# Input-weight splits moved from ScalarE and GpSimd to VectorE, and a transpose moved into the first key/value matmuls

## The chip, the cores and the metric

One NeuronCore of one Trainium2 chip runs the kernel. The metric is the device time of one execution in microseconds (us). The engines are TensorE (PE: matmuls, and PEld: its weight loads), VectorE (DVE), ScalarE (ACT), GpSimd (POOL) and SyncE (SP), which issues most DMAs. Each runs its own instructions in order; semaphores tie them together.

## The reference

`x` is 1024 tokens by 256 features. Attention is linear: keys are normalised and multiplied by values, and the sum over all tokens is one vector A.

```python
mod = (silu(c) @ wmod)                         # sa, ca, ga, sb, cb, gb, 256 each
h = layernorm(x) * (1 + ca) + sa
Q, K, V = split(h @ W_in.T + b_in)             # 256 features each
Q, K = rope(Q, 128), rope(K, 128)
A = sum over tokens of (K / max(|K|, 1e-12)) * V
x = x + ga * ((A * Q) @ W_out.T + b_out + h)
h = layernorm(x) * (1 + cb) + sb
w1, w2, w3 = ternary(w1), ternary(w2), ternary(w3)
x = x + gb * ((sigmoid(h @ w1.T) * (h @ w2.T)) @ w3.T)
```

`ga` and `gb` are first pushed away from zero, to a size of at least 0.25. The +X of the attention is the modulated `h`.

## The kernel before

The 1024 tokens are 8 tiles of 128, handled as 4 pairs (pair i is tiles 2i and 2i+1). Everything below the number 0 as first argument is the first layer norm and the attention, 1 is the second layer norm and the FFN.

For each pair: `norm_stats` on VectorE (lines 407 to 419), `inv_std` on GpSimd (683 to 690), `norm_apply` on VectorE for pairs 0 and 1 (421) and on ScalarE for pairs 2 and 3 (286), `turn` on TensorE (768, four transposes into PSUM), `modulate` on ScalarE (274, writes `hm`), `split_hm` on VectorE (429, `hm` into a high part `hm_hi` rounded to fp32r and the rest `hm_lo`). `kv_tiles` (780) then forms keys and values of one tile in one PSUM bank with seven matmuls of 512 columns: `hm_hi` by `w_hi` (two), `hm_lo` by `w_hi` (two), `hm_hi` by `w_lo` (two), and one of ones by the two bias rows in `brow_r`. For that the weights too are split in two: `w_hi` on ScalarE (296, key and value columns) and on VectorE (552, query columns), `w_lo = w_in - w_hi` on GpSimd (697 to 702, 732). The bias sits twice in `brow`, rows 0 and 32. ScalarE rounds it into `brow_r` (301), and GpSimd puts the remainder in row 32 (705).

TensorE starts with 11 matmuls of ones (`WARM_UP`, 849), computes the first modulation columns (852), turns pair 0, runs `KEEP_WARM` more matmuls of ones (854), turns pair 1 (855), and then does `kv_tiles(0, 1)` (856). After that: the gate columns (859), `gamma(0)` (860, the size of w1, from ScalarE's `abs_sums(0)`), `turn(0, 2)`, `kv_tiles(2)`, `turn(0, 3)` and so on. `kv_tiles(0, 1)` goes through both tiles term by term: eight matmuls with `w_hi`, then four with `w_lo` and two of the bias.

ScalarE's order around this is `w_hi` (296), `modulate(0, 0)`, `brow_r`, `modulate(0, 1)`, `abs_sums(0)`, `norm_apply(0, 2)`, `norm_apply(0, 3)`, `modulate(0, 2)`, and then tile by tile a copy of the keys and values out of PSUM (328) with a sum of squares (332). VectorE's order is written out in lines 461 to 487 and 544 to 604: after the four `norm_stats` and the gate (478 to 488) comes `split_hm(0, 2)`, then per pair `rope_k`, `norm_guard`, `times_v`, `sum_kv`. It ends with `wa` (603), on which all `y` matmuls of TensorE wait (932). After them TensorE runs the FFN, `up` (946) and the down projection (1002, 1009).

The loads are issued by SyncE in the order of lines 231 to 250: x tiles 0 and 1, the first modulation weights, x tiles 2 and 3, the key and value weights, x tiles 4 to 7, and the rest. ScalarE issues five small ones (262 to 271).

Of the kernel before, what the change touches and what calls it, by code (L numbers as in the profile page):

```python
# [22 lines left out]
F32 = mybir.dt.float32  # L23
# [15 lines left out]
PAIRS = TILES // 2  # L39
N = S // NH  # L40
WARM_UP = 11
KEEP_WARM = 4
EPS = 1e-5
MIN_NORM = 1e-12
QUANT_EPS = 1e-8
# [4 lines left out]
def adaln_block(nc, x_in, w_in_t, b_in, b_q_cols, w_out_t, b_out_cols, w1_t, w2_t, w3_t, c_cols, wmod,  # L50
# [3 lines left out]
    with ctx:  # L54
# [171 lines left out]
        @block.sync  # L226
        def _(sp):
            xv = x_in.rearrange("(p t) d -> p t d", t=TILES)
            wv = w_in_t.rearrange("(k p) n -> p k n", p=P)
            wmv = wmod.rearrange("(k p) n -> p k n", p=P)  # L230
            sp.dma_start(x[:, 0:2, :], xv[:, 0:2, :]).then_inc(x_loaded[0], 16)
            sp.dma_start(wm[:, :, 0:GA * D], wmv[:, :, 0:GA * D]).then_inc(wm_a_loaded, 16)
            sp.dma_start(x[:, 2:4, :], xv[:, 2:4, :]).then_inc(x_loaded[1], 16)
            sp.dma_start(w_in[:, :, 0:2 * D], wv[:, :, 0:2 * D]).then_inc(w_kv_loaded, 16)
            sp.dma_start(x[:, 4:8, :], xv[:, 4:8, :]).then_inc(x_loaded[2], 16)
            sp.dma_start(wm[:, :, GA * D:SB * D], wmv[:, :, GA * D:SB * D]).then_inc(wm_ga_loaded, 16)
            sp.dma_start(w1[:, :, :], w1_t.rearrange("(k p) n -> p k n", p=P)).then_inc(ffn_loaded[0], 16)
# [22 lines left out]
        def _(act):  # L260

            act.dma_start(c[:, :], c_cols).then_inc(c_loaded, 16)
            act.dma_start(ident[:, :], ident_in).then_inc(ident_loaded, 16)
            nc.scalar.preload_act_table(ACT.Sigmoid)
            act.wait_ge(c_loaded, 16)
            nc.scalar.activation(sig_c[:, :], c[:, :], ACT.Sigmoid).then_inc(sig_c_ready, 1)
            act.wait_ge(brow_zeroed, 1)
            for r in (0, 32):
                act.dma_start(brow[r:r + 1, :], b_in[:, 0:2 * D]).then_inc(brow_loaded, 16)
            act.dma_start(bq[:, :], b_q_cols).then_inc(bcol_loaded, 16)  # L270
            act.dma_start(bo[:, :], b_out_cols).then_inc(bcol_loaded, 16)

# [19 lines left out]
                    nc.scalar.activation(xn[:, t, :], src[:, t, :], ACT.Identity, bias=neg_mean_rstd[:, layer, t:t + 1],  # L292
                                         scale=rstd[:, layer, t:t + 1]).then_inc(xn_ready, 1)

            act.wait_ge(w_kv_loaded, 16)
            nc.scalar.activation(w_hi[:, :, 0:2 * D], w_in[:, :, 0:2 * D], ACT.Identity).then_inc(w_hi_ready, 1)

            act.wait_ge(mod_a_ready, 2)
            modulate(0, 0)
            act.wait_ge(brow_loaded, 32)  # L300
            nc.scalar.activation(brow_r[:, :], brow[:, :], ACT.Identity).then_inc(brow_hi_ready, 1)
            modulate(0, 1)

            def spread_rows(i, src, r):
# [94 lines left out]
        def _(dve):  # L399
# [58 lines left out]
            def misc_cols(v0, v1):  # L458
                return misc[:, MOD0 + v0 * KC:MOD0 + v1 * KC]
# [2 lines left out]
            norm_stats(0, 0)  # L462
            dve.wait_ge(sig_c_ready, 1)
            nc.vector.tensor_tensor(silu_c[:, :], c[:, :], sig_c[:, :], ALU.mult).then_inc(silu_ready, 1)  # L464
            norm_apply(0, 0)
            dve.wait_ge(x_loaded[1], 16)
            norm_stats(0, 1)
            dve.wait_ge(mod_summed, 1)
            nc.vector.tensor_scalar(scale1[:, :], misc_cols(CA, GA), 1.0, None, ALU.add).then_inc(mod_a_ready, 1)
            nc.vector.tensor_copy(mod[:, SA, :], misc_cols(SA, CA)).then_inc(mod_a_ready, 1)  # L470
            norm_apply(0, 1)
            split_hm(0, 0)
            dve.wait_ge(x_loaded[2], 16)
            norm_stats(0, 2)
            split_hm(0, 1)
# [73 lines left out]
            rope_k(0)  # L549
            norm_guard(0)  # L550
            dve.wait_ge(w_q_loaded, 16)
            nc.vector.tensor_copy(w_hi[:, :, 2 * D:], w_in[:, :, 2 * D:]).then_inc(w_hi_ready, 1)
            split_hm(0, 3)
            times_v(0)
            sum_kv(0)
            quantise(0, 0, 1)
# [120 lines left out]
        def _(pool):  # L677
# [16 lines left out]
            inv_std(0, 1)  # L694


            def w_lo_part(n, cs):
                pool.wait_ge(w_hi_ready, n)
                nc.gpsimd.tensor_tensor(w_lo[:, :, cs], w_in[:, :, cs], w_hi[:, :, cs].bitcast(F32), ALU.subtract
                                        ).then_inc(w_lo_ready, 1)  # L700

            w_lo_part(1, slice(0, 2 * D))
            pool.wait_ge(brow_hi_ready, 1)
            pool.wait_ge(w_lo_ready, 1)
            nc.gpsimd.tensor_tensor(brow_r[32:33, :], brow[32:33, :], brow_r[32:33, :].bitcast(F32), ALU.subtract
                                    ).then_inc(brow_lo_ready, 1)
            pool.wait_ge(brow_lo_ready, 1)
            inv_std(0, 2)
            inv_std(0, 3)

# [18 lines left out]

            rope_k_sum(0)  # L730
            inv_norm(0)
            w_lo_part(2, slice(2 * D, 3 * D))
            rope_k_sum(1)
            inv_norm(1)
            rope_k_sum(2)
# [23 lines left out]
        def _(pe):  # L759
# [17 lines left out]
                last.then_inc(turned, 1)  # L777


            def kv_tiles(*tiles):  # L780
                def term(t, x_part, w_part, first=False):
                    for k in range(KC):
                        nc.tensor.matmul(kv_bank[t][:, :], x_part[:, k, t * P:(t + 1) * P], w_part[:, k, 0:2 * D],  # L783
# [10 lines left out]
                for t in tiles:  # L794
                    pe.wait_ge(hm_lo_ready, t // 2 + 1)
                    term(t, hm_lo, w_hi)
                for t in tiles:
                    pe.wait_ge(w_lo_ready, 1)
                    term(t, hm_hi, w_lo)
                    pe.wait_ge(brow_lo_ready, 1)  # L800
                    nc.tensor.matmul(kv_bank[t][:, :], ones_r[:, 0:P], brow_r[:, :], start=False, stop=True
# [50 lines left out]
            mod_columns(SA, GA)  # L852
            turn(0, 0, first=True)
            keep_warm(bank[6], KEEP_WARM)
            turn(0, 1)
            kv_tiles(0, 1)
            pe.wait_ge(wm_ga_loaded, 16)
            pe.wait_ge(mod_a_ready, 2)
            mod_columns(GA, SB)
# [22 lines left out]
            def q_part(h, m, done):  # L882
                cs = slice(2 * D + m * P, 2 * D + (m + 1) * P)
                terms = [(w_hi, hm_hi), (w_hi, hm_lo), (w_lo, hm_hi)]
                for i, (w, t) in enumerate(terms):
                    if i == 2:
                        pe.wait_ge(w_lo_ready, 2)
                    for k in range(KC):
                        last = nc.tensor.matmul(q_bank[h][m][:, :], w[:, k, cs], t[:, k, cols(h)],
                                                start=(i == 0 and k == 0), stop=(i == 2 and k == KC - 1))  # L890
# [167 lines left out]
```

## Time and profile before

| | |
|---|---|
| median of 3 runs | 94.31 us (94.1 to 94.64) |
| the profiled execution | 95.11 us |
| its span in the trace | 93.2 us |
| TensorE matmul, busy | 84.6 us (91%) |
| VectorE, busy | 73.2 us (79%) |
| ScalarE, busy | 50.1 us (54%) |
| GpSimd, busy | 27.0 us (29%) |

The span is what the trace covers; 1.9 us of the profiled execution lie around it. "Idle before" is the time an engine stood still just ahead of an instruction, with what ended it. A granted clock of 1.00 is TensorE at 2.4 GHz, 0.50 is 1.2 GHz. A busy share says only that an engine had something to do: which engine sets the end has to be read from the chain that ended last, which follows each wait back to what released it.

### The profile page before, as it was taken

Reading aid. Unit: us, or ns where it says so; the run is one execution under the profiler, and the core shown is the slowest. Engines: PE = TensorE matmul, PEld = TensorE weight load, DVE = VectorE, ACT = ScalarE, POOL = GpSimd, SP = SyncE. Lnnn points to the kernel's source line nnn. Section 1 sums busy time; section 2 is a strip of 40 time slices with the busy share of each in tenths; the row PEclk is TensorE's granted clock in tenths of the full one; section 3 lists DMA queues with packets and bytes.
Section 4 is the critical chain, followed back from the end, with each engine's and each line's share of the span. In section 5 each row is a group of like instructions: output and inputs, shape, how many; then the busy total and the mean of one; then the engine's idle time right before and its main releaser. Section 6 shows DMA issues by size and latency. Waiting matters only on the chain.

```text
span 93.2 us, 1407 instructions
## 1 busy us (share of the span) xinstructions
PE 84.6 (91%) x461; PEld 70.9 (76%) x461; DVE 73.2 (79%) x183; ACT 50.1 (54%) x97; POOL 27.0 (29%) x39
## 2 busy tenths in 40 slices
PE   3969829999999998997999999999999999999960
PEld 3749428798888885684977979998888888999950
DVE  4057699907999889999974387995999999998660
ACT  2200827657999995954854044087997557710000
POOL 3021793330391616761343300056500000000000
PEclk9998555599999999999999999999999999999999
DMA  1699999999300000000000000000000000002341
GB/s 42 151 346 386 380 392 387 406 402 353 107 7 0 0 0 4 0 0 0 7 0 0 0 0 0 0 0 0 0 0 7 0 0 4 0 0 113 120 165 60
DMA packets 5307, 8.95 MB, mean 96 GB/s; under 512 B 818, under 2 KB 2738, under 8 KB 5300
## 3 DMA queue, kind: packets, MB, share of 16 engines
q1 hardware_dynamic: 4720, 8.78, 26.3%
q10 hardware_dynamic: 580, 0.07, 0.5%
q8 instruction: 4, 0.07, 0.3%
q14 instruction: 3, 0.02, 0.1%
HBM read 7.81 MB, written 1.05 MB: 95 GB/s over the span
## 4 chain that ended last, share of the span: by engine, by line
PE 58%; DVE 23%; DMA 7%; issue 3%; POOL 3%; ACT 1%; SPq 1%; DVEq 0%; POOLq 0%
PE bank L960 22%; PE bank L927 7%; DMA x<-x_in 7%; PE bank L1002 6%; PE bank L1009 5%; PE bank L783 5%; PE bank L923 5%; PE bank L775 4%; DVE xn L426 3%; DVE kv L526 2%; DVE ssq_min L520 2%; PE bank L916 2%; DVE ks L512 2%; DVE kv_sum L541 1%; DVE gate_size L447 1%
## 5 line engine op out<-in xcount | busy, mean ns | idle before, releaser
L960 PE MATMUL bank<-hm_hi,w12q 128*128 128x512 f32 (+1 forms) x52 | 14.8, 366 | 0.0
L960 PE MATMUL bank<-hm_lo,w12q 128*128 128x512 f32 (+1 forms) x52 | 14.4, 359 | 0.0
L281 ACT ACTIVATE hm<-bank,mod,scale 128x256 f32<-128x256 f32 x16 | 8.1, 561 | 8.2 <-PE bank L775 4.8
L686 POOL TENSOR_TENSOR rstd<-var_eps,minus_half 128x2 f32<-128x2 f32 x8 | 5.6, 698 | 21.9 <-DVE neg_mean L418 21.9
L1002 PE MATMUL bank<-w3q,hid_hi 128*128 128x256 f32 x48 | 10.7, 283 | 0.0
L960 PEld LDWEIGHTS bank<-hm_lo,w12q 128*128 128x128 f32 x52 | 9.2, 188 | 1.6
L960 PEld LDWEIGHTS bank<-hm_hi,w12q 128*128 128x128 f32 x52 | 9.0, 188 | 1.4
L1009 PE MATMUL bank<-w3q,hid_lo 128*128 128x256 f32 x40 | 9.9, 283 | 0.0
L386 ACT ACTIVATE sig<-bank 128x512 f32<-128x512 f32 (+1 forms) x12 | 7.1, 593 | 5.1 <-PE bank L960 5.1
L411 DVE BATCH_NORM_STATS2 stats<-x 128x6 f32<-128x256 f32 x16 | 6.0, 416 | 3.6 <-DMA x<-x_in 3.5
L1002 PEld LDWEIGHTS bank<-w3q,hid_hi 128*128 128x128 f32 x48 | 8.7, 192 | 0.0
L379 ACT ACTIVATE hid_hi<-hid 128x512 fp32r<-128x512 f32 (+1 forms) x12 | 7.6, 631 | 2.0 <-DVE hid L642 1.9
L642 DVE TENSOR_TENSOR hid<-bank,sig 128x512 f32<-128x512 f32 (+1 forms) x12 | 8.2, 687 | 0.1
L927 PE MATMUL bank<-wa,q 128*128 128x256 f32 x32 | 8.2, 380 | 0.0
L845 PE MATMUL bank<-ones_r 128*128 128x512 f32 x15 | 6.6, 612 | 1.5 <-POOL ones_r L680 1.5
L1009 PEld LDWEIGHTS bank<-w3q,hid_lo 128*128 128x128 f32 x40 | 7.7, 192 | 0.0
L775 PE MATMUL bank<-ident,xn 128*128 128x128 f32 x32 | 5.7, 308 | 2.2 <-DVE xn L426 2.2
L763 PEld LDWEIGHTS bank<-silu_c,wm 128*128 128x128 f32 x48 | 6.0, 191 | 1.5 <-DVE silu_c L464 1.1
L775 PEld LDWEIGHTS bank<-ident,xn 128*128 128x128 f32 x32 | 4.3, 159 | 3.4 <-DVE xn L426 2.9
L649 DVE TENSOR_TENSOR hid_lo<-hid,hid_hi 128x512 fp32r<-128x512 f32 x9 | 6.7, 744 | 0.0
L717 POOL TENSOR_TENSOR kr<-kc,ks 128x256 f32<-128x256 f32 x4 | 3.4, 858 | 10.7 <-DVE ks L512 10.7
L292 ACT ACTIVATE xn<-x,neg_mean_rstd,rstd 128x256 f32<-128x256 f32 x8 | 4.4, 592 | 4.0 <-POOL neg_mean_rstd L689 4.0
(107 smaller groups left out, 185.7 us busy)
## 6 DMA issues: line engine op xcount, KB each, us to landing
w<-w_t SPq DMA_DIRECT2D x2, 704.0 KB, 10.9
wm<-wmod SPq DMA_DIRECT2D x1, 768.0 KB, 12.3
out<-x SPq DMA_DIRECT2D x3, 256.0 KB, 2.1
w<-w_t SPq DMA_DIRECT2D x1, 640.0 KB, 12.0
x<-x_in SPq DMA_DIRECT2D x2, 256.0 KB, 5.5
wm<-wmod SPq DMA_DIRECT2D x1, 512.0 KB, 5.5
w_in<-w_in_t SPq DMA_DIRECT2D x1, 512.0 KB, 7.5
x<-x_in SPq DMA_DIRECT2D x1, 512.0 KB, 8.4
```

The costliest lines, as they stand in the source:

```text
L281: nc.scalar.activation(hm[:, k, pair_cols(i)], turn_bank[layer][i][:, k * 2 * P:(k + 1) * 2 * P], ACT.Identity, bias=mod[:, shift_c, k:k + ...
L379: nc.scalar.activation(hid_hi[r, j, cols(h)], hid[r, n % 3, :], ACT.Identity).then_inc(hid_hi_ready, 1)
L386: nc.scalar.activation(sig[r, n % 3, :], up_bank[n % 3][0][r, :], ACT.Sigmoid).then_inc(sig_ready, 1)
L411: nc.vector.bn_stats(stats[:, layer, t, :], src[:, t, :]).then_inc(stats_ready, 1)
L642: nc.vector.tensor_tensor(hid[r, n % 3, :], src, sig[r, n % 3, :], ALU.mult).then_inc(hid_ready, 1)
L649: nc.vector.tensor_tensor(lo, hid[r, n % 3, :], hid_hi[r, j, cols(h)].bitcast(F32), ALU.subtract).then_inc(hid_lo_ready, 1)
L775: last = nc.tensor.transpose(turn_bank[layer][i][:, at:at + P], xn[:, 2 * i + e, k * P:(k + 1) * P], ident[:, :])
L845: nc.tensor.matmul(dst[:, :], ones_r[:, 0:P], ones_r[:, :], start=True, stop=True)
L927: last = nc.tensor.matmul(y_bank[i][:, e * D:(e + 1) * D], q[:, k, t * P:(t + 1) * P], wa[:, k, :], start=False, stop=(e == 1 and k == KC ...
L960: last = nc.tensor.matmul(up_bank[n % 3][m][:, cs], w12q[:, k, c0[m]:c0[m] + P], t[:, k, h * N + cs.start:h * N + cs.stop], start=(i == 0 ...
L1002: last = nc.tensor.matmul(down_bank[t][:, 0:D], hid_hi[:, j, t * P:(t + 1) * P], w3q[:, j, :], start=(j == 0), stop=(j == FULL))
L1009: nc.tensor.matmul(down_bank[t][:, 0:D], hid_lo[:, j, t * P:(t + 1) * P], w3q[:, j, :], start=False, stop=False)
```

## The change

High and low parts of the key and value weights, and the low parts of the query weights and of the bias row, are formed on VectorE. The low parts are formed one k half at a time. The bias rows are loaded ahead of the identity matrix on ScalarE's queue, and rounded ahead of everything but the sigmoid of c. SyncE issues the key and value weights ahead of x tiles 2 and 3. VectorE's statistics of pair 1 come behind the first weight parts, and `split_hm(0, 0)` comes ahead of `norm_apply(0, 1)`. TensorE turns pair 1 behind the eight `w_hi` matmuls of `kv_tiles(0, 1)`, and runs five instead of four matmuls of ones.

```diff
-KEEP_WARM = 4
+KEEP_WARM = 5
@@ SyncE
+            sp.dma_start(w_in[:, :, 0:2 * D], wv[:, :, 0:2 * D]).then_inc(w_kv_loaded, 16)
             sp.dma_start(x[:, 2:4, :], xv[:, 2:4, :]).then_inc(x_loaded[1], 16)
-            sp.dma_start(w_in[:, :, 0:2 * D], wv[:, :, 0:2 * D]).then_inc(w_kv_loaded, 16)
@@ ScalarE
             act.dma_start(c[:, :], c_cols).then_inc(c_loaded, 16)
+            act.wait_ge(brow_zeroed, 1)
+            for r in (0, 32):
+                act.dma_start(brow[r:r + 1, :], b_in[:, 0:2 * D]).then_inc(brow_loaded, 16)
             act.dma_start(ident[:, :], ident_in).then_inc(ident_loaded, 16)
             nc.scalar.preload_act_table(ACT.Sigmoid)
             act.wait_ge(c_loaded, 16)
             nc.scalar.activation(sig_c[:, :], c[:, :], ACT.Sigmoid).then_inc(sig_c_ready, 1)
-            act.wait_ge(brow_zeroed, 1)
-            for r in (0, 32):
-                act.dma_start(brow[r:r + 1, :], b_in[:, 0:2 * D]).then_inc(brow_loaded, 16)
+            act.wait_ge(brow_loaded, 32)
+            nc.scalar.activation(brow_r[:, :], brow[:, :], ACT.Identity).then_inc(brow_hi_ready, 1)
...
-            act.wait_ge(w_kv_loaded, 16)
-            nc.scalar.activation(w_hi[:, :, 0:2 * D], w_in[:, :, 0:2 * D], ACT.Identity).then_inc(w_hi_ready, 1)
             act.wait_ge(mod_a_ready, 2)
             modulate(0, 0)
-            act.wait_ge(brow_loaded, 32)
-            nc.scalar.activation(brow_r[:, :], brow[:, :], ACT.Identity).then_inc(brow_hi_ready, 1)
             modulate(0, 1)
@@ VectorE
             nc.vector.tensor_tensor(silu_c[:, :], c[:, :], sig_c[:, :], ALU.mult).then_inc(silu_ready, 1)
+            dve.wait_ge(brow_hi_ready, 1)
+            nc.vector.tensor_tensor(brow_r[32:33, :], brow[32:33, :], brow_r[32:33, :].bitcast(F32), ALU.subtract
+                                    ).then_inc(brow_lo_ready, 1)
             norm_apply(0, 0)
-            dve.wait_ge(x_loaded[1], 16)
-            norm_stats(0, 1)
+            def w_hi_part(cs):
+                nc.vector.tensor_copy(w_hi[:, :, cs], w_in[:, :, cs]).then_inc(w_hi_ready, 1)
+            def w_lo_part(k, cs, n):
+                dve.wait_ge(w_hi_ready, n)
+                nc.vector.tensor_tensor(w_lo[:, k, cs], w_in[:, k, cs], w_hi[:, k, cs].bitcast(F32), ALU.subtract
+                                        ).then_inc(w_lo_ready, 1)
+            dve.wait_ge(w_kv_loaded, 16)
+            w_hi_part(slice(0, 2 * D))
             dve.wait_ge(mod_summed, 1)
             nc.vector.tensor_scalar(scale1[:, :], misc_cols(CA, GA), 1.0, None, ALU.add).then_inc(mod_a_ready, 1)
             nc.vector.tensor_copy(mod[:, SA, :], misc_cols(SA, CA)).then_inc(mod_a_ready, 1)
+            w_lo_part(0, slice(0, 2 * D), 1)
+            dve.wait_ge(x_loaded[1], 16)
+            norm_stats(0, 1)
+            split_hm(0, 0)
             norm_apply(0, 1)
-            split_hm(0, 0)
+            w_lo_part(1, slice(0, 2 * D), 1)
...
-            nc.vector.tensor_copy(w_hi[:, :, 2 * D:], w_in[:, :, 2 * D:]).then_inc(w_hi_ready, 1)
+            w_hi_part(slice(2 * D, 3 * D))
             split_hm(0, 3)
+            for k in range(KC):
+                w_lo_part(k, slice(2 * D, 3 * D), 2)
             times_v(0)
@@ GpSimd
-            def w_lo_part(n, cs):
-                pool.wait_ge(w_hi_ready, n)
-                nc.gpsimd.tensor_tensor(w_lo[:, :, cs], w_in[:, :, cs], w_hi[:, :, cs].bitcast(F32), ALU.subtract
-                                        ).then_inc(w_lo_ready, 1)
-            w_lo_part(1, slice(0, 2 * D))
-            pool.wait_ge(brow_hi_ready, 1)
-            pool.wait_ge(w_lo_ready, 1)
-            nc.gpsimd.tensor_tensor(brow_r[32:33, :], brow[32:33, :], brow_r[32:33, :].bitcast(F32), ALU.subtract
-                                    ).then_inc(brow_lo_ready, 1)
-            pool.wait_ge(brow_lo_ready, 1)
...
-            w_lo_part(2, slice(2 * D, 3 * D))
@@ TensorE
-            def kv_tiles(*tiles):
+            def kv_tiles(*tiles, turn_next=None):
...
                     term(t, hm_lo, w_hi)
+                if turn_next is not None:
+                    turn(0, turn_next)
                 for t in tiles:
-                    pe.wait_ge(w_lo_ready, 1)
+                    pe.wait_ge(w_lo_ready, KC)
                     term(t, hm_hi, w_lo)
...
-            turn(0, 1)
-            kv_tiles(0, 1)
+            kv_tiles(0, 1, turn_next=1)
...
-                        pe.wait_ge(w_lo_ready, 2)
+                        pe.wait_ge(w_lo_ready, 2 * KC)
```

## Rows read from the trace of the kernel before

**Rows 1.** The page's chain that ended last, shares of the span by engine.
```profile
PE 58%; DVE 23%; DMA 7%; issue 3%; POOL 3%; ACT 1%; SPq 1%; DVEq 0%; POOLq 0%
```

**Rows 2.** The chain in order of time: start us, duration us, engine and line.
```profile
21.41 1.03 ACT hm L281 x2
22.47 0.44 DVE hm_hi L433
...
43.65 0.50 PE bank L916
```

**Rows 3.** Timeline, TensorE, 9 to 21 us: start, duration, instruction, [idle before, releaser].
```profile
9.18 2.06 PE L845 MATMUL bank<-ones_r 128*128 128x512 f32 x4
...
13.39 1.11 PE L775 MATMUL bank<-ident,xn 128*128 128x128 f32 x4 [2.15 <-DVE xn L426]
...
14.16 2.05 PE L783 MATMUL bank<-w_hi,hm_hi 128*128 128x512 f32 x4
...
16.01 1.91 PE L783 MATMUL bank<-w_hi,hm_lo 128*128 128x512 f32 x4
...
20.74 0.64 PE L775 MATMUL bank<-ident,xn 128*128 128x128 f32 x4
```

**Rows 4.** Timeline, VectorE and GpSimd, where both work, 10 to 29 us.
```profile
10.44 2.89 DVE L426 TENSOR_SCALAR xn<-x,meanvar,rstd 128x256 f32<-128x256 f32 x2 [0.68 <-POOL rstd L686]
...
10.84 2.35 POOL L699 TENSOR_TENSOR w_lo<-w_in,w_hi 128x1024 fp32r<-128x1024 f32 x1 [0.16 <-ACT w_hi L296]
...
13.33 1.47 POOL L705 TENSOR_TENSOR brow_r<-brow,brow_r 1x512 fp32r<-1x512 f32 x1
...
13.71 1.64 DVE L437 TENSOR_TENSOR hm_lo<-hm,hm_hi 128x512 fp32r<-128x512 f32 x1
...
24.73 0.42 DVE L514 TENSOR_TENSOR kv<-kv_in 128x256 f32<-128x256 f32 x1
...
26.63 1.69 POOL L699 TENSOR_TENSOR w_lo<-w_in,w_hi 128x512 fp32r<-128x512 f32 x1
...
27.08 1.52 DVE L526 TENSOR_TENSOR kv<-kr,kv_in 128x256 f32<-128x256 f32 x1
```

**Rows 5.** Timeline, ScalarE, VectorE and GpSimd, 15 to 20 us.
```profile
15.27 0.74 DVE L411 BATCH_NORM_STATS2 stats<-x 128x6 f32<-128x256 f32 x2
15.46 1.38 ACT L314 ACTIVATE size_a<-w 128x1408 f32<-128x1408 f32 x1
...
16.41 0.42 DVE L433 CAST hm_hi<-hm 128x512 fp32r<-128x512 f32 x1
16.64 0.73 POOL L686 TENSOR_TENSOR rstd<-var_eps,minus_half 128x2 f32<-128x2 f32 x1 [1.84 <-DVE neg_mean L418]
...
16.86 0.69 DVE L437 TENSOR_TENSOR hm_lo<-hm,hm_hi 128x512 fp32r<-128x512 f32 x1
...
19.79 1.09 ACT L292 ACTIVATE xn<-x,neg_mean_rstd,rstd 128x256 f32<-128x256 f32 x2 [1.01 <-POOL neg_mean_rstd L689]
```

**Rows 6.** Stretches: PE, PEld, DVE, ACT, POOL busy, granted clock, DMA share, GB/s.
```profile
8.50:9.00 0.50, 0.50 (x6) 0.50 (x6) 0.50 (x2) 0.00 (x0) 0.00 (x0) 0.80 1.04 416
...
18.50:19.00 0.50, 0.50 (x3) 0.33 (x2) 0.20 (x2) 0.28 (x1) 0.22 (x1) 0.50 1.02 403
```

**Rows 7.** Timeline, what waited for the first loads, 7 to 11 us.
```profile
7.14 0.74 DVE L426 TENSOR_SCALAR xn<-x,meanvar,rstd 128x256 f32<-128x256 f32 x2 [0.82 <-POOL rstd L686]
...
8.39 0.75 DVE L411 BATCH_NORM_STATS2 stats<-x 128x6 f32<-128x256 f32 x2 [0.51 <-DMA x<-x_in]
...
9.70 1.06 ACT L296 ACTIVATE w_hi<-w_in 128x1024 fp32r<-128x1024 f32 x1 [4.30 <-DMA w_in<-w_in_t]
```

**Rows 8.** DMA issues of ScalarE's queue: KB each, median us to landing.
```profile
ident<-ident_in ACTq DMA_DIRECT2D x1, 64.0 KB, 5.3
...
c<-c_cols ACTq DMA_DIRECT2D x1, 1.0 KB, 4.4
bq<-b_q_cols ACTq DMA_DIRECT2D x1, 1.0 KB, 5.6
```

## The prediction

> **What bounds the kernel now.** I read the chain that ended last first: TensorE has 58% of it and VectorE 23% [rows 1]. In order of time it has three stretches. Up to 21.4 us it is mostly TensorE. At 21.41 ScalarE's `modulate(0, 2)` ends TensorE's hold, and from 22.47, where VectorE splits pair 2, the chain stays on VectorE (with two short steps over GpSimd) until `wa`. At 43.65 it goes to TensorE and stays there to the down projection [rows 2]. The last stretch has no part of the change and no gap. So the time of this change is the shift of one moment, 43.65, and that is the sum of two numbers: how much earlier or later `split_hm(0, 2)` starts (now 22.47), and how much shorter or longer VectorE's work from there on becomes.
>
> Next I read the timeline between 9 and 20 us, where the change lies. TensorE ends its four matmuls of ones at 11.24 (9.18 + 2.06), stands idle for 2.15 us for `xn` of pair 1, turns it at 13.39 and begins the key and value matmuls at 14.16 [rows 3]. The reason for the wait is in the rows of the two other engines: `xn` of pair 1 took VectorE 2.89 us, two instructions that take 0.74 for pair 0 [rows 4, 7], and they end as GpSimd's 2.35 us `w_lo` ends. `hm_lo` beside GpSimd's 1.47 us bias remainder took 1.64, against 0.69 for pair 1. `times_v(0)` beside the second `w_lo` took 1.52, and an instruction of that shape takes 0.42 [rows 4, 5]. The third view is the clock: it fell inside the stretch 8.50 to 9.00 (mean 0.80), behind the one-column matmuls of the modulation, and was still 0.50, the 1.2 GHz level, at 18.50 to 19.00 [rows 6]. After that it is 1.00. So nearly all of `kv_tiles(0, 1)` ran at half clock, four matmuls in 1.85 us (14.16 to 16.01) [rows 3].
>
> **The bias rows.** ScalarE issues two loads of 2 KB before the identity, about 1 us of issuing that pushes the identity and the table load back by as much. `c` landed 4.4 us after its issue, the identity after 5.3, `bq` after 5.6 [rows 8]. With issue near 1.4 the bias lands at 5.8 to 7.0; the rounding costs ScalarE some 0.6 and the remainder VectorE 0.69 at most (it has the length of the `hm_lo` row, on one partition). VectorE idles for 0.82 us ahead of 7.14 [rows 7], so an early landing is hidden there, and a late one eats the idle time up to the arrival of the key weights: landing + 0.6 + 0.7 + 0.7 (`xn`) stays under 9.2 up to a landing at 7.2. Cost zero, at most 0.5 if it landed at 7.7. The identity lands near 7.5 (2.2 + 5.3), before it is used at 8.6: nothing, and pair 0 has 0.8 us in reserve anyway, by the next part.
>
> **Key weights ahead of x tiles 2 and 3.** Now x tiles 2 and 3 land at 8.39 and the key weights at about 9.65 (ScalarE waited for them until 9.70) [rows 7]. In the other order the weights, twice as large, land between 8.4 and 9.65, and x at 9.65. I take 9.2: x, a quarter of a megabyte, comes behind them and takes 0.4 to 0.7 us of the queue at the 400 GB/s or so that it moves [rows 6].
>
> **VectorE up to the first key matmul.** From 9.2: the cast of 1024 elements, twice the 0.42 of 512 [rows 5], 0.8; the two tiny mod copies 0.15; `w_lo` of one half, 0.69 like `hm_lo`; `norm_stats(0, 1)` 1.14 (15.27 to 16.41) [rows 5]; the cast `hm_hi` 0.42. Sum 9.2 + 0.05 + 0.8 + 0.15 + 0.69 + 1.14 + 0.42 = 12.45 for the first key matmul, against 14.16: 1.7 earlier. ScalarE's `hm` of pair 0 is done by 11.2, hence the reserve. Then `hm_lo` to 13.1, `xn` of pair 1 to 13.85, the second `w_lo` half to 14.5, `norm_stats(0, 2)` to 15.7. All are in time for TensorE. ScalarE loses its `w_hi` of 1.06 [rows 7], which costs nothing now either.
>
> Here a row decides what an overlap costs. In the new order `hm_hi` and `hm_lo` of pair 0 lie beside GpSimd's `rstd` of pair 1. Before, `hm_lo` of pair 1 (16.86) lay beside the `rstd` of 16.64 to 17.37 and took 0.69, as much as anywhere else [rows 5]. So I add nothing. The Trainium skill (SBUF — State Buffer, Who interferes with whom) says that a VectorE instruction with two SBUF inputs and a GpSimd instruction that reads SBUF exclude each other for a whole instruction. By that rule the start would be up to 0.7 later and the sum up to 0.7 higher; the trace agrees for the large GpSimd instructions and not for this tiny one.
>
> **The turn in the middle.** This is what speaks against the change. Before, pair 1 was turned first, so ScalarE had modulated it and began `abs_sums(0)` at 15.46 [rows 5]. Now `turn(0, 1)` stands behind eight matmuls. Let T be the end of `modulate(0, 1)`. All at 1.2 GHz: 12.45 + 1.85 + 1.7 (the 1.91 of the second four less their overlap) + 1.11 for the turn + 0.04 + 1.02 = 18.2. At 2.4 GHz from the start: 12.45 + 0.95 + 0.85 + 0.64 + 1.06 = 15.95, with the 0.64 of the turn at 20.74 [rows 3]. What hangs on T: `split_hm(0, 1)`, behind it `norm_stats(0, 3)`, then GpSimd's `rstd`, then `xn` of pair 3 on ScalarE, which stands ahead of `modulate(0, 2)`. Before, from the start of that split (16.41) to the start of that `xn` (19.79) it was 3.38, and `xn` took 1.09 [rows 5]. So `split_hm(0, 2)` starts at T + 0.04 + 3.38 + 1.09 + 0.04 + 1.03 + 0.04 = T + 5.6. It has its place on the chain from T = 16.9 on. `abs_sums(0)` and `norm_apply(0, 2)` fit in between.
>
> Where is T? The clock came back some 19.0 - 14.16 = 4.9 us after the key matmuls had begun, 5.6 after the turn. The same wait from 12.45 gives 17.3, and T = 18.2. But TensorE's pause ahead of them shrinks from 2.15 us to 0.7 (the fifth matmul of ones ends near 11.7), which speaks for an earlier return; back at about 15.6, T is 17.5. I take 17.65. `split_hm(0, 2)` then starts at 23.25, 0.8 **later** than before, though the key matmuls began 1.7 earlier. TensorE isn't late there: the six matmuls left, 1.3 to 2.6 us behind the turn, and the gate columns (about 0.8) end by 20.2, and `modulate(0, 2)` can't begin before T + 4.5 = 22.2 anyway.
>
> **The query weights.** Two `w_lo` halves of 128x256 are added between the split of pair 3 and `times_v(0)`: twice 0.42, of which 0.08 each overlaps, 0.7. `times_v(0)` loses its stall, 1.52 to 0.42, 1.1 [rows 4]. Net -0.4. GpSimd has nothing urgent there. Pipelines behind it move along: `rope_k`, `sum_kv` and TensorE's short stop for the modulation columns all wait for VectorE. If `times_v(0)` kept its stall, +1.1.
>
> **The sum.** +0.8 - 0.4 = +0.4 against the profiled execution, 95.11 to 95.5, the span 93.2 to 93.6. Taken over to the median of the runs, 0.8 lower than the profiled one: 94.31 + 0.4 = 94.7. This case's own range comes from T (17.3 to 18.2) and the landing (8.4 to 9.65): 94.2 to 95.3.
>
> **The rivals.**
> *The clock is back when the key matmuls begin.* Five matmuls of ones instead of four and a pause a third as long; against it speaks that the four, 2.06 us dense, didn't raise it. T = 15.95, the split of pair 2 at 21.55, -0.9, and -0.4 on top: -1.3, 93.0.
> *The bias row or the key weights come late.* VectorE waits for both in order, ahead of `xn` of pair 0 and of all its work. From a landing of the bias beyond 7.2 or of the weights beyond 9.2, each 0.1 us is 0.1 us of T. A bias landing at 7.7 adds 0.5: +0.4 + 0.5 = +0.9, 95.2; with TensorE at 1.2 GHz somewhat longer, 95.4. The DMA engines' full load (a share of 1.04, 416 GB/s) [rows 6] speaks for it, the early issue against it.
> *The later turn costs nothing.* If ScalarE's and VectorE's pieces of pair 3 had slack that I don't see, only the query part remains: -0.4, 93.9.
>
> **How the numbers follow.** My forecast 0.48, the fast clock 0.30, late loads 0.10, the free turn 0.12. A measurement tells 0.5% (0.47 us) from no change. The forecast's range lies across that bound: 0.28 within, 0.20 slower. The fast clock is faster; late loads slower; of the free turn 0.08 within and 0.04 faster. So faster 0.34, same 0.36, slower 0.30. The likeliest case alone has 94.2 to 95.3; since cases of both signs hold the chance, the range reaches from the fast clock, 92.9, to the late loads, 95.4.
>
> **What would show it.** The first key matmul at 12.2 to 12.8 (else the part on VectorE is wrong); no `xn` or `times_v` above 0.5 us (else the stall isn't GpSimd's); `modulate(0, 1)` ending at 17.3 to 18.2 and `split_hm(0, 2)` 5.6 later, with VectorE idle for over 1 us ahead of it and TensorE idle ahead of `turn(0, 2)`; the granted clock at 0.50 when the key matmuls start. If it is 1.00 there, the first rival holds. The prediction is wrong if that clock is wrong, or if the bound of the stretch to 43.65 isn't VectorE.

## The result, and the profile after

| | before | after |
|---|---|---|
| median of 20 runs each | 94.34 us | 93.49 us |
| lowest and highest | 94.1 to 95.02 | 92.83 to 95.05 |
| the profiled execution | 95.11 us | 94.64 us |
| its span | 93.2 us | 92.7 us |
| VectorE, busy | 73.2 us | 72.1 us |
| GpSimd, busy | 27.0 us | 21.8 us |

The change made the kernel a little faster. Of its 20 runs, 12 took 92.8 to 93.9 us and 8, the profiled one among them, took 94.6 to 95.1, and the ratio to the kernel before, 0.9873 (95% interval 0.9849 to 0.9897), leaves these 8 out. That ratio alone would give 1.2 us; by all runs the medians are 0.85 us apart and the means 0.59 (94.44 and 93.85). The forecast was 94.7, a little slower; the range, 92.9 to 95.4, holds the result, but its direction is wrong.

The chain that ended last, from the page after, answers to [rows 1]:

```profile
PE 60%; DVE 21%; DMA 6%; issue 4%; ACT 3%; POOL 3%; SPq 0%; DVEq 0%; POOLq 0%
```

The same chain in order of time (start, duration, what), from `modulate(0, 1)` to the first `y` matmul, answers to [rows 2]:

```profile
15.94 1.04 ACT hm L283 x2
17.00 0.44 DVE hm_hi L430
...
19.39 0.70 POOL rstd L701
...
20.38 1.10 ACT xn L294 x2
21.48 0.92 ACT hm L283 x2
22.43 0.44 DVE hm_hi L430
...
43.18 0.50 PE bank L920
```

`split_hm(0, 2)` starts at 22.43 against 22.47, the first `y` matmul at 43.18 against 43.65. From there to the end it is 49.5 us in both, so the whole difference of this pair of executions, 0.47 us, is there. But another engine holds 22.43: before it was TensorE's `turn(0, 2)`, now it is ScalarE and VectorE behind `modulate(0, 1)`, as the prediction said.

TensorE and ScalarE in the timeline after (start, duration, instruction), answering to [rows 3] and [rows 5], and two stretches with the granted clock third from the right, answering to [rows 6]:

```profile
9.89 2.48 PE L850 MATMUL bank<-ones_r 128*128 128x512 f32 x5
...
12.18 1.91 PE L786 MATMUL bank<-w_hi,hm_hi 128*128 128x512 f32 x4
...
13.88 1.59 PE L786 MATMUL bank<-w_hi,hm_lo 128*128 128x512 f32 x4
...
15.31 0.60 PE L778 MATMUL bank<-ident,xn 128*128 128x128 f32 x4
...
15.94 1.03 ACT L283 ACTIVATE hm<-bank,mod,scale 128x256 f32<-128x256 f32 x2 [4.57 <-PE bank L778]
```

```profile
8.00:8.50 0.50, 0.50 (x5) 0.50 (x5) 0.50 (x3) 0.00 (x0) 0.00 (x0) 0.63 1.00 398
...
14.50:15.00 0.50, 0.50 (x3) 0.40 (x2) 0.44 (x4) 0.00 (x0) 0.00 (x0) 0.54 1.11 398
```

The matmuls of ones (9.89 to 12.37) run straight into the key matmuls at 12.18. There is no pause at all. The clock fell inside 8.00 to 8.50 and came back just before 15.00, while the last of the eight `w_hi` matmuls ran. So the turn took 0.60 and started at 15.31.

VectorE after, answering to [rows 4] and [rows 7]:

```profile
8.36 0.69 DVE L468 CAST w_hi<-w_in 128x1024 fp32r<-128x1024 f32 x1
...
9.47 0.68 DVE L472 TENSOR_TENSOR w_lo<-w_in,w_hi 128x512 fp32r<-128x512 f32 x1
...
11.38 0.69 POOL L701 TENSOR_TENSOR rstd<-var_eps,minus_half 128x2 f32<-128x2 f32 x1 [3.65 <-DVE neg_mean L415]
11.41 0.45 DVE L430 CAST hm_hi<-hm 128x512 fp32r<-128x512 f32 x1
...
11.89 0.69 DVE L434 TENSOR_TENSOR hm_lo<-hm,hm_hi 128x512 fp32r<-128x512 f32 x1
...
12.15 0.48 POOL L704 TENSOR_TENSOR neg_mean_rstd<-neg_mean,rstd 128x2 f32<-128x2 f32 x1
...
12.50 0.73 DVE L423 TENSOR_SCALAR xn<-x,meanvar,rstd 128x256 f32<-128x256 f32 x2
```

```profile
27.04 0.76 DVE L472 TENSOR_TENSOR w_lo<-w_in,w_hi 128x256 fp32r<-128x256 f32 x2
27.71 0.42 DVE L539 TENSOR_TENSOR kv<-kr,kv_in 128x256 f32<-128x256 f32 x1
```

`w_hi` starts at 8.36, without a wait. The two `xn` of pair 1 take 0.73, against 2.89. `hm_lo` of pair 0 takes 0.69, against 1.64, though GpSimd's `rstd` (until 12.07) and its next product (from 12.15) lie beside it. `times_v(0)` takes 0.42, against 1.52, behind the two new halves of 0.76 together.

### The profile page after: what moved, and what is told of

It reads as the page before. It is cut to its first block, busy times and chain, and to the rows that moved or that the text cites. A ratio compares the mean times of both kernels' runs of the same rounds, so it can differ in the third digit from the quotient of the medians.

```text
span 92.7 us, 1409 instructions
## 1 busy us (share of the span) xinstructions
PE 84.2 (91%) x462; PEld 70.8 (76%) x462; DVE 72.1 (78%) x189; ACT 49.3 (53%) x96; POOL 21.8 (24%) x36
## 4 chain that ended last, share of the span: by engine, by line
PE 60%; DVE 21%; DMA 6%; issue 4%; ACT 3%; POOL 3%; SPq 0%; DVEq 0%; POOLq 0%
PE bank L964 22%; PE bank L931 7%; PE bank L1006 6%; DMA wm<-wmod 6%; PE bank L1013 5%; PE bank L927 5%; PE bank L778 4%; PE bank L786 3%; PE bank L766 3%; PE bank L850 2%; ACT hm L283 2%; DVE ssq_min L533 2%; PE bank L920 2%; DVE ks L525 2%; DVE kv_sum L554 1%
## 5 line engine op out<-in xcount | busy, mean ns | idle before, releaser
L964 PE MATMUL bank<-hm_hi,w12q 128*128 128x512 f32 (+1 forms) x52 | 14.8, 365 | 0.0
L766 PEld LDWEIGHTS bank<-silu_c,wm 128*128 128x128 f32 x48 | 6.5, 205 | 1.9 <-DVE silu_c L461 1.5
L430 DVE CAST hm_hi<-hm 128x512 fp32r<-128x512 f32 x8 | 3.4, 427 | 5.7 <-ACT hm L283 5.5
L766 PE MATMUL bank<-silu_c,wm 128*128 128x1 f32 x48 | 6.2, 253 | 1.1 <-DMA wm<-wmod 1.1
L850 PEld LDWEIGHTS bank<-ones_r 128*128 128x128 f32 x16 | 4.7, 306 | 2.5 <-POOL ones_r L695 1.5
## 6 DMA issues: line engine op xcount, KB each, us to landing
w<-w_t SPq DMA_DIRECT2D x1, 640.0 KB, 12.4
```

Of the source, the lines that this page charges most:

```text
L766: last = nc.tensor.matmul(misc[:, MOD0 + m:MOD0 + m + 1], wm[:, k, m * P:(m + 1) * P], silu_c[:, k:k + 1], start=(k == 0), stop=(k == KC - 1))
L850: nc.tensor.matmul(dst[:, :], ones_r[:, 0:P], ones_r[:, :], start=True, stop=True)
L964: last = nc.tensor.matmul(up_bank[n % 3][m][:, cs], w12q[:, k, c0[m]:c0[m] + P], t[:, k, h * N + cs.start:h * N + cs.stop], start=(i == 0 ...
```

## The experiments

TensorE's clock takes another course from one execution of the same kernel to the next. Therefore each trace is read at its own landmarks: when the clock fell and came back, when the key matmuls began, when `modulate(0, 1)` ended, when `split_hm(0, 2)` began, and when the first `y` matmul began. All in us:

| trace | clock fell, back | key matmuls | `modulate(0, 1)` ends | `split_hm(0, 2)` | first `y` | span |
|---|---|---|---|---|---|---|
| before | 8.8, 19.0 | 14.16 | 15.56 | 22.47 | 43.65 | 93.2 |
| after | 8.1, 15.0 | 12.18 | 16.97 | 22.43 | 43.18 | 92.7 |
| e1, after | 17.4 (first fall) | 11.46 | 15.09 | 20.52 | 41.29 | 90.8 |
| e9, after | 9.4, 12.8 | 11.65 | 15.78 | 21.23 | 41.96 | 91.5 |
| e2, four ones | 8.9, 12.4 | 11.63 | 15.57 | 21.03 | 41.78 | 91.3 |
| e3, turn first | 8.1, 18.3 | 14.13 | 15.54 | 22.15 | 42.92 | 92.5 |
| e4, dense columns | 9.5, 12.9 | 12.85 | 16.38 | 21.83 | 42.61 | 92.3 |
| e5, before | 9.5, 16.3 | 13.93 | 15.34 | 21.59 | 42.77 | 92.3 |
| e6, before + query part | 8.8, 19.0 | 13.74 | 15.15 | 22.23 | 42.99 | 92.5 |
| e7, key part on GpSimd | 9.3, 12.7 | 11.35 | 16.21 | 21.66 | 42.41 | 92.0 |
| e8, statistics first | 8.1, 15.0 | 12.17 | 16.96 | 21.22 | 41.97 | 91.5 |
| e10, statistics first | 17.3 (first fall) | 11.40 | 15.01 | 19.60 | 40.39 | 89.9 |
| e11, old load order | 7.9, 14.7 | 12.35 | 16.95 | 22.40 | 43.16 | 92.7 |
| e12, statistics and turn first | 8.5, 11.9 | 13.51 | 14.81 | 19.58 | 40.34 | 89.9 |

In e2, e4, e7 and e9 the clock fell a second time, at 19.2 to 19.8, and was back at 22.6 to 23.2.

### The changed kernel again

No edit.

> The changed kernel, unaltered, for a second trace. In the first one the clock fell at about 8.1 us, came back at about 15.0, modulate(0, 1) ended at 16.97 and wa at 43.2, a span of 92.7; the median of the runs corresponds to a span near 91.5. Theory A (the clock): a trace near the median shows the same VectorE chain, but modulate(0, 1) ends 1.0 to 1.5 us earlier, because TensorE is at 2.4 GHz for most of the eight w_hi matmuls of kv_tiles(0, 1). Theory B (the loads): the clock moves as in the first trace, and the key matmuls begin 1 us or more earlier than 12.2 because the key weights or the bias rows landed earlier. Time 93.2 to 93.8.

> The changed kernel, unaltered, beside the next three on the same chip: 93.2 to 93.6. Its trace shows split_hm(0, 2) 5.4 to 5.5 us behind the end of modulate(0, 1), and the first y matmul 20.75 us behind that split, whatever the clock does.

Measured: 93.27 us (4 runs, 92.63 to 93.64; ratio 0.9881, 0.9833 to 0.993) and 93.53 us (6 runs, 92.46 to 94.63; ratio 0.989, 0.9844 to 0.9936). The trace of e1, TensorE, ScalarE and VectorE:

```profile
8.51 0.69 DVE L468 CAST w_hi<-w_in 128x1024 fp32r<-128x1024 f32 x1
...
9.21 1.40 PE L850 MATMUL bank<-ones_r 128*128 128x512 f32 x5
...
11.46 1.19 PE L786 MATMUL bank<-w_hi,hm_hi 128*128 128x512 f32 x4 [0.86 <-DVE hm_hi L430]
...
12.49 1.09 PE L786 MATMUL bank<-w_hi,hm_lo 128*128 128x512 f32 x4
...
13.42 0.60 PE L778 MATMUL bank<-ident,xn 128*128 128x128 f32 x4
...
14.06 1.03 ACT L283 ACTIVATE hm<-bank,mod,scale 128x256 f32<-128x256 f32 x2 [3.48 <-PE bank L778]
...
20.52 0.43 DVE L430 CAST hm_hi<-hm 128x512 fp32r<-128x512 f32 x1 [2.01 <-ACT hm L283]
```

Here the clock hadn't fallen yet when the key matmuls ran: the eight take 1.03 and 0.93 (11.46 to 12.49 to 13.42), about half of [rows 3], and `modulate(0, 1)` ends at 15.09, 1.88 earlier than in the first trace after. `split_hm(0, 2)` follows by 1.91 and the first `y` matmul by 1.89. Of these 1.88, 1.16 lie in the eight matmuls, the turn and its modulation (15.09 - 11.46 against 16.97 - 12.18), and 0.72 in an earlier start (11.46 against 12.18). The start owes most of it to the clock too: the ones ended at 10.61 and not at 12.37, and the key matmuls waited for VectorE's `hm_hi` alone, which the sooner end of the modulation columns had brought forward. `w_hi` began no earlier (8.51 against 8.36), so it wasn't the loads. Theory A holds, theory B falls. The 1.88 are more than the 1.0 to 1.5 expected, and this execution, 92.63, is the shortest of its four and not one near the median. In the traces after, `split_hm(0, 2)` starts 5.46, 5.43 and 5.45 us behind the end of `modulate(0, 1)`, and the first `y` matmul 20.75, 20.77 and 20.73 us behind that.

### Four matmuls of ones

```diff
-KEEP_WARM = 5
+KEEP_WARM = 4
```

> The changed kernel with four matmuls of ones instead of five. Theory A: with 0.43 us less of dense work ahead of the key matmuls the clock returns later in more of the executions: 93.9 to 94.6. Theory B: the fifth matmul only fills idle time: as the changed kernel, 93.4 to 93.6.

Measured: 93.96 us, but of 4 runs (92.82 to 94.89; ratio 0.9861, 0.9821 to 0.99), two near 93 and two near 94.8. That can't tell the two theories apart. The two longer executions have a mean granted clock of 0.999 and no trace, so that a low clock made them long is not shown. The one trace had its clock back at 12.4, and no pause ahead of the key matmuls either. What the fifth matmul is worth stays open.

### The turn ahead of the key matmuls

```diff
-            kv_tiles(0, 1, turn_next=1)
+            turn(0, 1)
+            kv_tiles(0, 1)
```

> The changed kernel with turn(0, 1) back ahead of kv_tiles(0, 1). TensorE waits for xn of pair 1 until 13.25, then turns it: modulate(0, 1) ends near 15.3 whatever the clock, and the key matmuls begin near 14.0. My prediction's account (ScalarE and VectorE behind modulate(0, 1) set the start of split_hm(0, 2), 5.5 us after it): 1.0 us or more earlier on that side, until TensorE's turn(0, 2) takes over; split_hm(0, 2) at 21.0 to 22.3, 92.8 to 94.0. Rival: TensorE is the bound again as it was before the change, turn(0, 2) not ahead of 20.4: 93.9 to 94.3.

Measured: 93.68 us (10 runs, 92.56 to 94.73; ratio 0.9884, 0.9841 to 0.9927), no different from the changed kernel by these runs. Its trace, TensorE and ScalarE:

```profile
13.37 1.11 PE L778 MATMUL bank<-ident,xn 128*128 128x128 f32 x4 [0.91 <-DVE xn L423]
...
18.96 1.09 ACT L294 ACTIVATE xn<-x,neg_mean_rstd,rstd 128x256 f32<-128x256 f32 x2 [1.05 <-POOL neg_mean_rstd L704]
...
20.42 0.64 PE L778 MATMUL bank<-ident,xn 128*128 128x128 f32 x4
...
21.09 1.02 ACT L283 ACTIVATE hm<-bank,mod,scale 128x256 f32<-128x256 f32 x2 [1.04 <-PE bank L778]
```

`modulate(0, 1)` ends at 15.54, as expected, and `xn` of pair 3 is done at 20.05. But TensorE, with its clock down until 18.3, comes to `turn(0, 2)` only at 20.42, and `modulate(0, 2)` waits for it: `split_hm(0, 2)` at 22.15. That is 0.28 earlier than in the first trace after, whose clock fell at the same 8.1, and as the rival said, TensorE is the bound again in such an execution. So the turn in the middle neither made the gain nor undid it: it trades the one bound for the other.

Both traces lost the clock at 8.1. With a pause of 0.91 us ahead of 13.37 it was back at 18.3, without a pause at 15.0. But in the kernel before, with pauses of 2.15, 2.74 and 1.87 (first trace, e5, e6), it was back at 19.0, 16.3 and 19.0: the longest pause went with the earliest return. That a pause delays the return is not shown.

### Dense work between the modulation columns

```diff
                                                 silu_c[:, k:k + 1], start=(k == 0), stop=(k == KC - 1))
+                    if v0 == SA and k == KC - 1:
+                        keep_warm(bank[6], 1)
```

> The changed kernel with four more matmuls of ones, one behind each of the first four modulation columns, so that TensorE does dense work where its clock falls today. Theory A: if the clock stays at 2.4 GHz through the key matmuls, modulate(0, 1) ends at 15.0 to 15.9 in every execution and the time is 92.6 to 93.2, with little spread. Theory B: nothing gained, and the 0.9 us more ahead of turn(0, 0) are hidden or cost up to 0.3: 93.5 to 93.9.

Measured: 94.23 us (10 runs, 93.08 to 96.22; ratio 0.9949, 0.9907 to 0.9991). The clock fell all the same, at 9.5, and was back at 12.9; the four ones among the columns didn't prevent that. The key matmuls began at 12.85, 1.2 later than in e9, whose clock went the same way. `modulate(0, 1)` ended 0.6 later and the span is 0.8 longer, 92.3 against 91.5. The attempt costs what it adds, and its time lies above what either theory expected.

### The kernel before again

No edit.

> The kernel before, unaltered, for a second trace with TensorE's clock in another course. Theory (clock seldom matters before): the stretch from split_hm(0, 2) to the first y matmul stays 21.2 us, and split_hm(0, 2) moves by 0.6 us at most from its 22.47, since xn of pair 1 is late by GpSimd's stall at any clock and ScalarE's own chain to modulate(0, 2) takes over from TensorE. Rival: it moves with the clock as much as in the changed kernel (1.9 us between two traces).

Measured: 94.22 us, one run. The trace, VectorE and TensorE:

```profile
10.22 2.88 DVE L426 TENSOR_SCALAR xn<-x,meanvar,rstd 128x256 f32<-128x256 f32 x2 [0.68 <-POOL rstd L686]
...
13.16 1.12 PE L775 MATMUL bank<-ident,xn 128*128 128x128 f32 x4 [2.74 <-DVE xn L426]
...
16.18 0.42 DVE L433 CAST hm_hi<-hm 128x512 fp32r<-128x512 f32 x1
...
21.59 0.43 DVE L433 CAST hm_hi<-hm 128x512 fp32r<-128x512 f32 x1 [0.81 <-ACT hm L281]
```

The stretch from `split_hm(0, 2)` to the first `y` matmul is 42.77 - 21.59 = 21.18, as in the first trace (21.18). `split_hm(0, 2)` comes 0.88 earlier than there, more than the 0.6 expected: the clock, back at 16.3, took TensorE off the bound, and then the chain behind `split_hm(0, 1)` at 16.18 holds it (5.41 us, the same length as after). That chain hangs on the stalls and not on the clock: pair 1 is turned at 13.16, since `xn` took 2.88 beside GpSimd here too, and `hm_lo` and the statistics of pair 2 follow it. So the kernel before also gains from a better clock, and as far as so few traces show, less: 21.6 is its earliest in two traces, 20.5 that of the changed one in three.

### The query part alone

```diff
             split_hm(0, 3)
+            for k in range(KC):
+                dve.wait_ge(w_hi_ready, 2)
+                nc.vector.tensor_tensor(w_lo[:, k, 2 * D:], w_in[:, k, 2 * D:], w_hi[:, k, 2 * D:].bitcast(F32),
+                                        ALU.subtract).then_inc(w_lo_ready, 1)
...
-            w_lo_part(2, slice(2 * D, 3 * D))
...
```

> The kernel before with one part of the change: the low parts of the query weights on VectorE. By the account (times_v(0) loses a 1.1 us stall, two instructions add 0.7): the stretch from split_hm(0, 2) to the first y matmul falls from 21.2 to 20.75, and the time by 0.4: 93.8 to 94.0. Rival: the stall only moves to another instruction of VectorE or to GpSimd's own steps: no change, 94.2 to 94.5.

Measured: 93.94 us (10 runs, 93.55 to 94.86; ratio 0.9966, 0.9928 to 1.0005). VectorE in its trace:

```profile
26.84 0.75 DVE L556 TENSOR_TENSOR w_lo<-w_in,w_hi 128x256 fp32r<-128x256 f32 x2
27.51 0.41 DVE L526 TENSOR_TENSOR kv<-kr,kv_in 128x256 f32<-128x256 f32 x1
```

The two halves take 0.75, and `times_v(0)` behind them 0.41, without its stall. The stretch is 42.99 - 22.23 = 20.76, against 21.18. The trace shows the 0.42 exactly as the sum had it; the time, 0.36 below the median of before (94.3), is as expected, though its interval just touches no change.

### The key part's low half back on GpSimd

```diff
-            w_lo_part(0, slice(0, 2 * D), 1)
...
-            w_lo_part(1, slice(0, 2 * D), 1)
@@ GpSimd
             inv_std(0, 1)
+            pool.wait_ge(w_hi_ready, 1)
+            nc.gpsimd.tensor_tensor(w_lo[:, :, 0:2 * D], w_in[:, :, 0:2 * D], w_hi[:, :, 0:2 * D].bitcast(F32),
+                                    ALU.subtract).then_inc(w_lo_ready, 1)
...
```

> The changed kernel with the low parts of the key and value weights back on GpSimd (one instruction, behind inv_std(0, 1)), all else as changed. If GpSimd's lock was what held pair 1: xn of pair 1 stalls again for about 2 us, turn(0, 1) starts at 14.8 or later in every trace, and the time is 94.0 to 94.5. Rival (what counts is only the earlier start of the key matmuls, which stays): 93.3 to 93.6.

Measured: 94.02 us (10 runs, 93.76 to 96.34; ratio 0.9983, 0.9947 to 1.0018). VectorE, GpSimd, TensorE:

```profile
11.65 2.80 DVE L423 TENSOR_SCALAR xn<-x,meanvar,rstd 128x256 f32<-128x256 f32 x2
11.78 2.51 POOL L709 TENSOR_TENSOR w_lo<-w_in,w_hi 128x1024 fp32r<-128x1024 f32 x1
...
14.50 0.66 PE L777 MATMUL bank<-ident,xn 128*128 128x128 f32 x4 [0.52 <-DVE xn L423]
```

The stall is back: `xn` takes 2.80 beside the 2.51 of `w_lo`, and the turn waits until 14.50 (expected: 14.8 or later). The clock took nearly the same course as in e9; against that trace `modulate(0, 1)` ends 0.43 later, `split_hm(0, 2)` starts 0.43 later, and the span is 0.5 longer. The median is 0.5 to 0.75 above those of the changed kernel. GpSimd's hold on VectorE was what had to go; an earlier start of the key matmuls (11.35) alone doesn't pay.

### Statistics of pair 3 first

The traces after leave VectorE idle for 2.03 us ahead of `split_hm(0, 1)` (1.09 and 0.57 in e9 and e1), and `xn` of pair 3 then waits for statistics that stand behind that split.

```diff
-            split_hm(0, 1)
             norm_stats(0, 3)
+            split_hm(0, 1)
```

> The changed kernel with norm_stats(0, 3) ahead of split_hm(0, 1) on VectorE. By the account, split_hm(0, 2) starts 5.45 us behind the end of modulate(0, 1) because xn of pair 3 waits for these statistics; without that wait abs_sums(0), two norm_apply and modulate(0, 2) take 1.4 + 1.1 + 1.1 + 1.0 = 4.65: 0.7 to 0.8 us earlier at any clock, 92.5 to 92.9. Rival: TensorE or the split of pair 1, which is now later, holds modulate(0, 2) and kv_tiles(2): 93.2 to 93.6.

> The kernel with norm_stats(0, 3) ahead of split_hm(0, 1) again, with more runs. If its gain of 1.2 us (split_hm(0, 2) 4.25 us behind modulate(0, 1) instead of 5.45) holds in every course of the clock: 92.2 to 92.5, 1.0 to 1.2 below the changed kernel. Rival (it was the luck of four runs): 93.0 or more.

Measured: 92.3 us (4 runs, 92.18 to 93.31; ratio 0.9805, 0.9733 to 0.9877), and 92.41 us (6 runs, 91.7 to 94.4; ratio 0.9777, 0.9739 to 0.9815), where the changed kernel beside it took 93.53. The trace of e8:

```profile
14.88 0.74 DVE L408 BATCH_NORM_STATS2 stats<-x 128x6 f32<-128x256 f32 x2
...
18.21 2.06 ACT L294 ACTIVATE xn<-x,neg_mean_rstd,rstd 128x256 f32<-128x256 f32 x4
...
20.18 1.00 ACT L283 ACTIVATE hm<-bank,mod,scale 128x256 f32<-128x256 f32 x2
...
21.22 0.43 DVE L430 CAST hm_hi<-hm 128x512 fp32r<-128x512 f32 x1 [1.24 <-ACT hm L283]
```

Its clock took the course of the first trace after, and up to `modulate(0, 1)` the two are alike to 0.01 us. Then the four `xn` of pairs 2 and 3 run in one go (2.06), and `split_hm(0, 2)` starts 1.21 earlier, 4.26 behind `modulate(0, 1)`. The 0.7 to 0.8 expected had added the parts up end to end; in the trace they overlap. The span falls from 92.7 to 91.5. In e10, whose clock went as in e1, it falls from 90.8 to 89.9, 0.9 only, and the chain shows why (TensorE from 18.5 on, first and last rows of its stretch):

```profile
17.40 1.12 PE bank L778 x4
18.51 2.48 PE bank L786 x6
...
31.99 0.80 PE bank L766 x8
...
32.81 0.04 DVE mod L585
...
40.39 0.50 PE bank L920
```

`turn(0, 2)`, at the lower clock from 17.4 on, takes 1.12 us, and `modulate(0, 2)` waits 0.23 for it. From that turn to the modulation columns at 31.99 TensorE is now the bound, and VectorE waits for it at 32.81; that later wait costs next to nothing, since the first `y` matmul stands 20.79 behind `split_hm(0, 2)`, as elsewhere. With e12 this is the fastest version of the study.

### The old order of the loads

```diff
-            sp.dma_start(w_in[:, :, 0:2 * D], wv[:, :, 0:2 * D]).then_inc(w_kv_loaded, 16)
             sp.dma_start(x[:, 2:4, :], xv[:, 2:4, :]).then_inc(x_loaded[1], 16)
+            sp.dma_start(w_in[:, :, 0:2 * D], wv[:, :, 0:2 * D]).then_inc(w_kv_loaded, 16)
```

> The changed kernel with x tiles 2 and 3 loaded ahead of the key weights again. By the account VectorE waits for the weights until about 9.6, 1.1 us later than now, and the key matmuls begin at 13.2 to 13.4: 0.7 to 1.1 us longer, 94.1 to 94.6. Rival (the clock sets the pace and returns at its own time, so a later start is half made good): 0.3 to 0.6 longer, 93.7 to 94.0.

Measured: 94.08 us (6 runs, 93.11 to 95.48; ratio 0.9889, 0.9844 to 0.9934): the medians say 0.5 slower, the ratio says the same as the changed kernel beside it (0.989). VectorE:

```profile
9.17 0.69 DVE L468 CAST w_hi<-w_in 128x1024 fp32r<-128x1024 f32 x1 [0.98 <-DMA w_in<-w_in_t]
...
9.78 0.15 DVE L478 TENSOR_SCALAR scale<-bank 128x2 f32<-128x2 f32 x1
```

`w_hi` began at 9.17, 0.8 later than in the first trace after. But its next instruction needs the modulation columns, which TensorE ended near 9.3 and 9.5 at the lower clock, and the next landmarks are within 0.2 us or equal. My 1.1 us was too much; between nothing and 0.5 stays open.

### Statistics and turn first

Both edits, of e8 and of e3.

> norm_stats(0, 3) ahead of split_hm(0, 1), and turn(0, 1) ahead of kv_tiles(0, 1). In e3_turn_first the place of the turn changed little, since ScalarE's chain behind modulate(0, 1) was the longer one. Here that chain is 1.2 us shorter, and TensorE, whose key matmuls begin 1.9 us later, should hold modulate(0, 2): 92.7 to 93.3, 0.4 to 0.9 slower than with the turn in the middle. Rival (the middle turn is worth nothing even so): 92.2 to 92.6.

Measured: 92.43 us (4 runs, 91.67 to 94.32; ratio 0.9731, 0.9687 to 0.9774). The trace, TensorE, ScalarE, VectorE:

```profile
13.10 0.66 PE L778 MATMUL bank<-ident,xn 128*128 128x128 f32 x4 [0.97 <-DVE xn L423]
...
17.85 0.64 PE L778 MATMUL bank<-ident,xn 128*128 128x128 f32 x4
...
18.52 1.02 ACT L283 ACTIVATE hm<-bank,mod,scale 128x256 f32<-128x256 f32 x2 [0.31 <-PE bank L778]
...
19.58 0.43 DVE L430 CAST hm_hi<-hm 128x512 fp32r<-128x512 f32 x1 [0.36 <-ACT hm L283]
```

`modulate(0, 2)` now waits for TensorE's turn (17.85 + 0.64), as I had said, but that point isn't later than in e10, whose `split_hm(0, 2)` stands at 19.60. The cost of 0.4 to 0.9 isn't there; the rival held. With 4 runs a small difference can't be excluded.

## Why the prediction was wrong

**The step that failed** is the end of `modulate(0, 1)` in "The turn in the middle": "I take 17.65". In the profiled execution it was 16.97, and in the two other traces of the changed kernel 15.78 and 15.09. Two terms of it were mis-sized. The larger is the way from the first key matmul to that end, 5.2 us in the forecast and 4.79, 4.13 and 3.63 in the traces, and what differs there is the clock. I let it come back 4.9 to 5.6 us behind the resumption of TensorE's work, or at about 15.6 at best, and took a value in between. It came back at 15.0, at 12.8, or hadn't fallen. I had named the shorter pause as a reason for an earlier return; whether it is the reason isn't shown. What sets the course of the clock stays open. The smaller term is the start of the key matmuls: 12.45 against 12.18, 11.65 and 11.46. `w_hi` started at 8.36 to 8.69 and not at 9.2: the weights, issued at 1.64, landed 6.6 us later, ahead even of the near end of my bounds. But that is little of it, since in e11 `w_hi` started at 9.17 and the key matmuls at 12.35. VectorE had `hm_hi` ready at 11.86, 11.59 and 11.41. In the first trace and in e9 it was TensorE's own matmuls of ones, ending at 12.37 and 11.74 with the clock down, that held the start; I had them end near 11.7 and VectorE hold it.

**The rival that held** is the first, "the clock is back when the key matmuls begin", with a price of -1.3. Its state was there in e1; in e9 the clock came back among them. By spans of e1 and e9 against the 93.2 of the profiled execution before it is -2.4 and -1.7; but the kernel before gains 0.9 in a better execution too (e5, 92.3), and against that it is -1.5 and -0.8, where the medians have -0.85. So the direction was lost with the end of `modulate(0, 1)`, which I set later than any of the three traces has it. Here luck made the miss smaller: the one execution before that I had was one with a late clock. Against e5, with `split_hm(0, 2)` at 21.59, the same 23.25 would have given +1.7 - 0.4 = +1.3. That the range holds 93.49 is owed to its lower end, which was this rival's; my own case began at 94.2.

**What held.** VectorE's start of pair 2's split sets the time up to the first `y` matmul, in all traces but e10. The distance from `modulate(0, 1)` to that split was forecast as 5.6 and is 5.43 to 5.46 in the three traces after, with exactly the chain that was named. The query part was forecast as -0.4 and is -0.43 (21.18 to 20.75), and -0.42 alone (e6). For the profiled pair the sum then reads: 16.97 + 5.46 = 22.43, 0.04 earlier and not 0.8 later, and -0.43 on top gives the measured -0.47 in place of +0.4. `xn` and `times_v(0)` lost their stalls; the bias row landed in time (rounded at 6.33, its remainder at 6.99 to 7.67) and delayed `xn` of pair 0 to 7.71, before the turn needed it. The stall as GpSimd's doing is shown by e7. That `hm_lo` beside `rstd` would cost nothing held too (0.69).

**What the rivals were worth otherwise.** "The later turn costs nothing" was right in its outcome: with the turn back in its place neither e3 nor e12 is measurably different. It was wrong in its reason, since ScalarE and VectorE had no slack there: e8 gains 1.2 us by shortening that very chain. The late loads didn't occur.

## What to carry to other kernels

Before summing terms that run on TensorE at one clock or the other, compare several executions of the kernel before, if there are any; with one trace alone, give the clock's early and late return a case each. When a step is moved behind others, follow everything that hangs on it until the next join: here it led to the statistics of pair 3, and reading that chain was worth more (1.1 us) than the change itself (0.85 us). And before two-input work goes to GpSimd, look at what VectorE has to do beside it: here the low parts cost VectorE 2.8 us of its own (0.68 + 0.69 + 0.76 for `w_lo`, 0.68 for the bias row), and on GpSimd they had cost it 4.2 in stalls (2.16 for `xn`, 0.95 for `hm_lo`, 1.10 for `times_v`).

## What the runs showed of the hardware

The same kernel met three courses of TensorE's clock in three traces: fallen at 8.1 and back at 15.0, fallen at 9.4 and back at 12.8 (and down again from 19.7 to 23.1), and no fall until 17.4, with spans of 92.7, 91.5 and 90.8. The Trainium skill (TensorE: Matmul & The Clock Gate, What's actually happening) says of the slow matmuls at the start of a kernel that their number differs from run to run, and puts the penalty of that ramp under 1% of a typical kernel's span. Here what differs from run to run is a fall in the middle of the kernel, and the three spans differ by 2%.

The granted clock of the profile reads 1.00 from 1.5 to 6.0 us in the trace before, while the eleven matmuls of ones there take 4.59 us, 0.42 each; at 1.00 in e1 five of the same shape took 1.40, 0.28 each. So a 1.00 ahead of the first fall in a trace, or as a mean of a run, doesn't prove the full clock; the length of the matmuls does.

A pause of TensorE of 0.9 us ahead of the key matmuls (e3) went with a return at 18.3, its absence with one at 15.0, when both had fallen at 8.1. These are two traces: in e12 the clock was back at 11.9, ahead of such a pause, and in e5, with the longest pause of all (2.74), at 16.3.

VectorE and GpSimd don't shut each other out for every pair of instructions. `hm_lo` beside GpSimd's two-column `rstd` took 0.69, its usual time, before [rows 5] and after, while GpSimd's product behind it took 0.48, against 0.20 for pair 3 in the same trace. In e1 too it was GpSimd that took longer: beside the split of pair 1, whose parts took their usual 0.43 and 0.69, its `rstd` took 0.96 and the product 0.67. The 1024-column `w_lo` of GpSimd held VectorE's `xn` until it ended in all four traces that have it, 2.80 to 2.89 us for the two.
